# First batch of a fused layer: the work ahead of the first scores in another order, and the second input's root on GpSimd

**Trace summary.** How to read it: one execution, slowest core, us unless ns; L and a number is a source line. 1 busy time by engine, 2 the same in 40 slices (tenths; PEclk the granted TensorE clock), 3 DMA queues, 4 the chain that set the end, 5 groups by cost and what they waited for, 6 DMA issues and landing times.

```text
span 2156.2 us, 67763 instructions
## 1 busy us (share of the span) xinstructions
PE 2096.9 (97%) x25532; PEld 1516.6 (70%) x25532; DVE 1380.8 (64%) x2141; ACT 1447.4 (67%) x1684; POOL 1101.2 (51%) x1064
## 2 busy tenths in 40 slices
PE   7899999999999999999999999999999999999987
PEld 6677676767767677676777767777676776767655
DVE  8566575766757576585666757566585665756644
ACT  4766667676676667667667676766767666675664
POOL 5464464635546354463645646355463544635432
PEclk9999999999999999999999999999999999999999
DMA  6444536455364553635445364553645545364433
GB/s 223 125 144 107 181 93 183 117 132 178 91 190 114 141 164 94 191 105 157 143 115 181 91 177 122 140 172 88 191 119 145 160 98 185 99 183 118 114 96 97
DMA packets 169731, 299.69 MB, mean 139 GB/s; under 512 B 25096, under 2 KB 114888, under 8 KB 157064
## 3 DMA queue, kind: packets, MB, share of 16 engines
q1 hardware_dynamic: 169224, 294.76, 48.2%
q10 hardware_dynamic: 256, 1.05, 0.2%
HBM read 174.63 MB, written 103.25 MB: 129 GB/s over the span
## 4 chain that ended last, share of the span: by engine, by line
PE 75%; DMA 6%; issue 5%; SPq 5%; DVE 4%; ACT 4%; POOL 1%; ACTq 0%; DVEq 0%; POOLq 0%
PE pair L1687 20%; PE pair L1458 18%; PE pair L1670 11%; PE pair L1467 10%; PE pair L1436 6%; PE pair L1450 4%; ACT probs L880 4%; SPq L472 3%; DMA qk_dram<-rot_b 3%; PE pair L1384 3%; DMA recip_rows<-recip_dram 2%; PE pair L1402 1%; DVE rot_b L1106 1%; PE pair L1625 1%; DMA acc_dram<-rs 1%
## 5 line engine op out<-in xcount | busy, mean ns | idle before, releaser
L880 ACT ACTIVATE probs<-pair 128x1024 f32<-128x1024 f32 x1152 | 1140.2, 1029 | 513.8 <-PE pair L1670 511.7
L750 POOL TENSOR_TENSOR h_lo<-h_sq,h_hi 128x512 fp32r<-128x512 f32 x256 | 409.2, 1599 | 476.3 <-DVE h_hi L1188 475.2
L1467 PE MATMUL pair<-wproj_hi,h_hi 64*128 64x256 f32 x2048 | 592.0, 289 | 0.0
L1467 PE MATMUL pair<-wproj_hi,h_lo 64*128 64x256 f32 x2048 | 574.0, 280 | 0.0
L1467 PE MATMUL pair<-wproj_lo,h_hi 64*128 64x256 f32 x2048 | 573.4, 280 | 0.0
L1458 PE MATMUL pair<-xT_hi,wfc_hi 64*128 64x256 f32 x2048 | 550.8, 289 | 11.7 <-POOL h_lo L750 7.2
L758 POOL TENSOR_SCALAR_AFFINE_SELECT probs<-probs 128x512 f32<-128x512 f32 x512 | 374.5, 749 | 352.9 <-ACT probs L880 352.9
L1687 PE MATMUL pair<-probs,v_sb 128*17 128x512 f32 (+3 forms) x6144 | 546.1, 488 | 0.9 <-ACT probs L880 0.9
L1458 PE MATMUL pair<-xT_lo,wfc_hi 64*128 64x256 f32 x2048 | 535.4, 280 | 0.0
L1458 PE MATMUL pair<-xT_hi,wfc_lo 64*128 64x256 f32 x2048 | 534.8, 280 | 0.0
L1670 PE MATMUL pair<-q_ring,k_ring 64*128 64x512 f32 (+3 forms) x3072 | 444.1, 356 | 23.4 <-ACT probs L880 13.9
(11 more groups left out here) (128 smaller groups left out, 2916.7 us busy)
## 6 DMA issues: line engine op xcount, KB each, us to landing
q_ring<-qk_dram SPq DMA_DIRECT2D x382, 128.0 KB
k_ring<-qk_dram SPq DMA_DIRECT2D x378, 128.0 KB
qk_dram<-planes SPq DMA_DIRECT2D x62, 512.0 KB, 2.9
qk_dram<-rot_b SPq DMA_DIRECT2D x62, 512.0 KB, 4.0
xn<-in_x SPq DMA_DIRECT2D x16, 1024.0 KB, 5.6
rs<-in_x SPq DMA_DIRECT2D x64, 256.0 KB, 2.8
acc_dram<-rs SPq DMA_DIRECT2D x64, 256.0 KB, 2.5
attn<-numer SPq DMA_DIRECT2D x256, 64.0 KB, 2.3
```

The lines of the kernel that those rows point to most:

```text
L750: pool.tensor_tensor(h_lo[i % HB][:, :], h_sq[i % HB][:, :], h_hi[i % HB][:, :].bitcast(F32), ALU.subtract).then_inc(h_lo_done, 1)
L880: act.activation(probs[BUFFER[n]][:, 2 * pr:2 * pr + 2, :], pair[m % NSLOT][:, :, :], ACT.Exp, scale=SCALE).then_inc(exp_done, 1)
L1467: return pe.matmul(proj_bank[:, t * D:(t + 1) * D], h[rows, a * T2 + t * P:a * T2 + (t + 1) * P], w[rows, f, :], start=i % ITEMS_OF_GROUP ...
```

**Starting point.**

| | before |
|---|---|
| median of 3 runs | 2158.65 us |
| lowest, highest | 2154.99, 2160.01 us |
| the profiled execution, its time | 2157.99 us |
| its span | 2156.2 us |
| granted TensorE clock, mean | 0.996 |
| TensorE matmul busy | 2096.9 us (97%) |
| VectorE, ScalarE, GpSimd busy | 1380.8, 1447.4, 1101.2 us |
| TensorE busy in 0 to 10 us, 10 to 20, 20 to 30 | 2.87, 8.55, 9.68 us |
| TensorE busy in 30 to 40 us, 40 to 50, 50 to 60 | 6.55, 9.60, 5.30 us |
| TensorE busy in 60 to 70 us, 70 to 80 | 10.00, 9.59 us |

**Computes.**

```python
xn = layernorm(x)                                   # over 256 channels
# attention, 16 heads of 16, causal, rotary positions
Q, K, V = xn @ Wq.T + bq, xn @ Wk.T + bk, xn @ Wv.T + bv
Q, K = rope(Q, pos), rope(K, pos)                   # pairs (even, odd) of channels
w = softmax(where(causal, Q @ K.T / 4, -1e9))
att = (w @ V) @ Wo.T + bo
# MLP, 1024 hidden units, then five steps of a spiking neuron
h = square(relu(xn @ W_fc.T))
y = h @ W_proj.T
for _ in range(5):
    reset = mem > 1
    mem = 0.9 * mem + y - reset
    spikes += mem > 1
out = x + att + spikes / 5
```

**Patch.** VectorE clears `pv_bank` at its very start and no longer behind `bound`. It rotates unit 2 ahead of the low part of unit 0, unit 3 ahead of the low part of unit 1, and replicates the bias between units 1 and 2. The steps of the hidden items and `bound` stand in another order. ScalarE loads the table of Exp in the middle of the opening and no longer at its end, leaves hidden item 1 to VectorE, and issues 6 ring transfers instead of 8; the other 2 go to SyncE, which also interleaves the stores of the units otherwise. GpSimd adds unit 2 ahead of part 1 of the low projection weight. The reciprocal root of the variance of the second input moves from ScalarE (Sqrt) and VectorE to GpSimd (a power). On TensorE the product of the bias stands behind turn 3 instead of turn 7.

```diff
--- before.py
+++ after.py
@@ -187,8 +187,8 @@
 
 
 
-FIRST_TURNS, ON_SCALAR = 12, 3
-WARM_UP, NORMS_BEHIND, BIAS_BEHIND = 24, 5, 7
+FIRST_TURNS = 12
+WARM_UP, NORMS_BEHIND, BIAS_BEHIND = 24, 5, 3
 VALUES_FIRST = {(0, 0): (0, 0), (0, 1): (0, 1), (0, 3): (1, 0), (0, 4): (1, 1), (1, 0): (2, 0), (1, 1): (2, 1),
                 (1, 3): (3, 0), (1, 4): (3, 1)}
 TAKE_V_FIRST = {(0, 3): (0,), (1, 0): (1,), (1, 3): (2,), (1, 4): (3,)}
@@ -417,7 +417,7 @@
 
             return halves_before(b, again) + g - (1 if final else 0)
 
-        FIRST_PARTS_Q, FIRST_PARTS_K = ((0, 0), (1, 0)), ((0, 0), (1, 1), (2, 0))
+        FIRST_PARTS_Q, FIRST_PARTS_K = ((0, 0), (1, 0), (2, 1)), ((0, 0), (1, 1), (2, 0))
 
         def first_ring(eng, dst, is_k, part, lo):
 
@@ -560,7 +560,7 @@
             def opening():
                 alone(sp, xT_ps, 4)
                 sp.dma_start(xn[:, :, :], rows(x, 1)).then_inc(x_in, 16)
-                for u, lo in ((0, 0), (0, 1), (1, 0), (1, 1), (2, 0), (2, 1), (3, 0), (3, 1)):
+                for u, lo in ((0, 0), (1, 0), (0, 1), (2, 0), (1, 1), (3, 0), (2, 1), (3, 1)):
                     first_store(u, lo)
                 for u in range(2):
                     alone(sp, first_out[u], 2 * 16)
@@ -705,7 +705,7 @@
 
             def root(xb):
 
-                base = (xb - 2) * LN_OPS
+                base = (xb - 1) * LN_OPS
                 pool.wait_ge(var_done, xb + 1)
                 chained(pool.tensor_tensor(ln_a[:, :], var[:, :], neg_half[:, :], ALU.pow))
                 pool.wait_ge(ln_step, base + 1)
@@ -763,12 +763,15 @@
                 low_proj(0)
                 sum_qk(0, 0, first_rot, first_rot_b)
                 sum_qk(0, 1, first_rot, first_rot_b)
+                sum_qk(0, 2, first_rot, first_rot_b)
                 low_proj(1)
-                sum_qk(0, 2, first_rot, first_rot_b)
+                h_low(0, 0)
                 low_proj(2)
-                h_low(0, 0)
                 low_proj(3)
-                for i in range(1, NFT):
+                for i in range(1, 5):
+                    h_low(0, i)
+                root(1)
+                for i in range(5, NFT):
                     h_low(0, i)
 
             def interval(b, att, last, more, norm, final=False, again=False):
@@ -892,6 +895,7 @@
             def first_hidden(i):
 
                 sq, hi = h_sq[i % HB][:, :], h_hi[i % HB][:, :]
+                act.wait_ge(h_hi_done, i)
                 act.wait_ge(relu_done, i + 1)
                 act.activation(sq, sq, ACT.Square).then_inc(sq_h, 1)
                 act.wait_ge(sq_h, i + 1)
@@ -915,33 +919,29 @@
                 high_weight(2)
                 high_weight(3)
                 high_weight(1)
+                load_table(ACT.Exp)
                 first_plane(0)
                 first_square(0)
                 first_plane(1)
                 first_square(1)
+                first_plane(2)
                 first_rectify(0)
                 first_hidden(0)
-                first_plane(2)
+                first_plane(3)
+                first_rectify(1)
                 first_square(2)
-                first_plane(3)
                 first_square(3)
-                first_rectify(1)
-                first_hidden(1)
                 first_rectify(2)
                 first_hidden(2)
-                first_rectify(3)
-                first_rectify(4)
+                for i in range(3, 6):
+                    first_rectify(i)
                 for s in planes_out:
                     act.wait_ge(s, 4 * 16)
                 act.wait_ge(cleared, 4)
                 for part, lo in FIRST_PARTS_K:
                     first_ring(act, k_ring, 1, part, lo)
-                first_rectify(5)
-                first_ring(act, q_ring, 0, 2, 1)
-                root_of_variance(1)
-                first_rectify(6)
-                first_rectify(7)
-                load_table(ACT.Exp)
+                for i in range(6, NFT):
+                    first_rectify(i)
 
             def interval(b, att, last, more, norm, final=False, again=False):
                 nb = b + 1
@@ -1187,6 +1187,11 @@
                 dve.wait_ge(sq_h, item + i + 1)
                 dve.tensor_copy(hi, sq).then_inc(h_hi_done, 1)
 
+            def first_activate(i):
+
+                dve.wait_ge(h_hi_done, i)
+                activate_h(0, i)
+
             def spikes(half, added, a, s, biased=None):
 
                 base = (half * 2 + a) * STEPS
@@ -1235,33 +1240,33 @@
                 low_fc(1)
                 dve.wait_ge(table_in, 16)
                 dve.wait_ge(consts_done, 2)
-                for u in range(4):
+                for u in range(2):
                     first_rotate(u, 0)
                     first_rotate(u, 1)
-                    if u in (1, 2):
-                        first_low(u - 1)
+                replicate_bias()
+                first_rotate(2, 0)
+                first_rotate(2, 1)
+                first_low(0)
+                first_rotate(3, 0)
+                first_rotate(3, 1)
                 first_sum(3)
+                first_low(1)
                 first_low(2)
                 first_low(3)
-                bound(0, first_norm_bank)
-                replicate_bias()
-                dve.memset(pv_bank, 0.0).then_inc(cleared, 1)
-                dve.wait_ge(h_hi_done, ON_SCALAR)
-                activate_h(0, 3)
+                first_activate(1)
                 low_weight(1)
                 whole_bias()
+                bound(0, first_norm_bank)
+                first_activate(3)
+                first_activate(4)
                 for t in range(NT):
                     statistics(1, t)
                 variance(1)
-                activate_h(0, 4)
-                first_root(1)
-                activate_h(0, 5)
+                first_activate(5)
+                first_activate(6)
                 take_y(ITEMS_OF_GROUP, 0)
-                activate_h(0, 6)
-                for t in range(0, 4):
-                    normalise(1, t)
-                activate_h(0, 7)
-                for t in range(4, NT):
+                first_activate(7)
+                for t in range(NT):
                     normalise(1, t)
 
             def interval(b, att, last, more, norm, final=False, again=False):
@@ -1351,6 +1356,7 @@
                 for n in range(4):
                     finish(b, n, end_bank)
 
+            dve.memset(pv_bank, 0.0).then_inc(cleared, 1)
             dve.memset(q_ring[:, :, :, :].bitcast(F32), 0.0).then_inc(cleared, 1)
 
             opening()
@@ -1712,6 +1718,7 @@
                     if t == NORMS_BEHIND:
                         norms(0, first_norm_bank, first_squares)
                     if t == BIAS_BEHIND:
+                        pe.wait_ge(rot_done, 4)
                         pe.wait_ge(wo_in, 16)
                         pe.wait_ge(bias_rep, KD)
                         split_product(bias_bank, [(bv_rep[:, k, :], wo_sb[:, k, :]) for k in range(KD)]
```

**Outcome.** The edit hardly moved the run time (-0.14%).

The changed kernel takes 2155.97 us (median of 20 runs, 2152.10 to 2158.78) against 2158.47 us before (20 runs): 0.9986 of it, 95% interval 0.9980 to 0.9992. The ratio is worth 3.0 us (the two medians lie 2.5 us apart). That is inside the predicted range, but little more than half of the 5.2 us forecast, and inside 0.2%.

The account below looks back on a forecast made before the run. In the opening of batch 0 TensorE was taken as bounded by what others deliver. First scores 5.7 us earlier, less up to 0.5 us for the memset, gave about 5.2 us less: 2153.4 us, range 2149.5 to 2158.0.

Parts of the forecast that it names:

- The ring transfers would start once the memset no longer gates them: Opening of batch 0: key transfers start near 45 us, before 47.26, set by hidden item 5; six issues at 0.9 us.
- The addition of unit 2 would start 3 us earlier: Opening of batch 0, GpSimd: the change starts the addition of unit 2 some 3 us earlier.
- The last low part would end near 37.5 us, and `bound` start near 41: Opening of batch 0: last low part near 37.5 us, before 41.0; `bound` near 41, before 43.8.
- TensorE's first wait would shrink by 2 us: Opening of batch 0: wait shrinks about 2 us; turns end near 52.7, before 55.0; last item rectified near 53.2, before 55.8.
- the way to a slower kernel: VectorE with hidden item 1 and GpSimd with the root starve TensorE's turns and first interval: 2161 us; over 0.2% slower: 0.04.
- First scores at 53.8 instead of 59.5 us: Opening of batch 0, TensorE: first scores come near 53.8 us instead of 59.5, 5.7 us earlier.
- The early memset would take back up to 0.5 us: VectorE's start: the memset, 0.48 us, delays the statistics and takes back up to 0.5 us of the gain.
- The root on GpSimd: Opening of batch 0: the root on GpSimd, ahead of hidden items 5 to 7, had no term in the sum.
- What the opening gains would pass to the end: Behind the first scores TensorE is almost always busy, so what the opening gains should pass to the end.

**Why the prediction had the time and not the reason.**

The main cause of the measured 3.0 us (0.9986, 0.9980 to 0.9992) is that the change puts eight more instructions early on GpSimd's list: the root of the second input, six operations and two semaphore instructions. Late in the run, in the second-last interval, GpSimd stands at a fixed place of its list for a wait that no semaphore explains: 2.85 us in the trace of the kernel before, in the middle of another root at 1983 us. TensorE then waits 3.0 us for a hidden item, and in this trace runs at the lower clock for 6.8 us behind it. With eight instructions more the place falls on an instruction that GpSimd idles 2.3 us for anyway. Eight tiny memsets added to GpSimd in the kernel before, and nothing else, took 0.9979 of its time (0.9970 to 0.9989); six of them, with which the place falls on masks that have nothing to wait for, took 1.0000 (0.9991 to 1.0009). Four kernels beside the one before leave the place exposed and took 0.9997 to 1.0000; five, the changed one among them, hide it behind the idle time and took 0.9979 to 0.9988 (one more, with other gains beside it, 0.9962).

- The ring transfers would start once the memset no longer gates them: failed. I put their start near 45 us, behind hidden item 5, whose buffer TensorE must free. The dependence was right, the time was not: item 5 was rectified at 50.4 us and the key transfers began at 50.5, later than the 47.3 us of before, where they stood ahead of that item. With the transfers put back ahead of item 5 in the changed kernel they began at 46.3, the first exponential at 57.7 instead of 60.6, and the kernel took 0.9962 (0.9950 to 0.9974) of before. The issues themselves were dearer in the forecast than measured: six took 4.0 us, not 5.4.
- The addition of unit 2 would start 3 us earlier: failed. It started at 30.25 us, before at 30.98, as the copy of the bias now stands ahead of unit 2's rotation and took 2.65 us.
- The last low part would end near 37.5 us, and `bound` start near 41: failed. They came at 41.5 and 44.5. VectorE came 0.6 us late out of the statistics (its early memset), replicated the bias in 2.65 us instead of 0.46 while GpSimd ran an addition, and its last two low parts took 4.5 us as before, again beside GpSimd. The forecast named none of this.
- TensorE's first wait would shrink by 2 us, its turns end near 52.7, and the last item be rectified by 53.2: failed. The wait shrank by 1.0 us, and a new one of 2.7 us arose: hidden item 2 on ScalarE now waits for item 1 on VectorE, which stands behind all the low parts (3.33 us idle). The turns ended at 57.0 and the last item was rectified by 57.7 (before 55.8). I had named this only as the way to a slower kernel.
- First scores at 53.8 instead of 59.5 us, 5.7 us gained: failed. They started at 59.95, and the first exponential moved from 60.4 to 60.6. This is the term that carried the whole forecast, and nothing of it came: the changed kernel with the root put back, which keeps the new order, took 0.9997 (0.9988 to 1.0006).
- The early memset would take back up to 0.5 us: right in size. The statistics began 0.6 us later, at 5.71 instead of 5.12 us.
- The root on GpSimd was given no gain of its own. None shows as work, but its instructions carry the result: with the root alone moved the kernel took 0.9985 (0.9976 to 0.9994).
- What the opening gains would pass to the end: borne out by the times, as the changed kernel with the key transfers ahead of item 5 took 0.9962 of before against 0.9986, though of the two single traces only 1.4 of 3.6 us were left at the end.

That the time lay in the range is luck: a forecast gain did not come, and another came that nobody had looked for.

What stays open: first, how long the wait is from one execution to the next. With six memsets added, and nothing that hides the place, three traces of three kernels show 1.1, 1.6 and 4.8 us. The two short ones cost TensorE at most 0.2 us and are the fastest executions of their kernels; the long one cost 2.6 us. That most executions have a long one is what the medians speak for, and no trace shows it.

Second, that the wait is for code is inferred. For it speak that it stands ahead of one fixed number in the list (behind 1,980 executed instructions of GpSimd in all five traces that show it), that it moves up the program by as many instructions as are added ahead of it, and that the queue q14, whose packets are of kind instruction, moves nothing between 260 and 1950 us of the kernel before, while three of its packets fall into 1982 to 1986 us:

```profile
q14 instruction: 3, 0.02, 1.7%
```

In the trace with the gap of 4.77 us it has one packet in 1977 to 1982 us, begun at 1980.0, 1.9 us ahead of the instruction that ends the gap. The view does not say for which engine a packet is.

The Trainium skill, page "Runtime: NRT & Kernel Launch", section "Instruction fetch mechanics", says that each engine's list is loaded in blocks of 256 instructions ahead of its execution, and that crossing into a block is mostly hidden. The first half would give such fixed places. If the wait is such a crossing, it was not hidden on GpSimd in these traces (2.85, 3.23 and 4.77 us). But 325 is not the first number behind a multiple of 256, and no run shows where the blocks begin. The same section says that a taken branch breaks the sequential loading, and a loop of thirteen rounds does end ahead of the place; no run here tests that. Nor was it tried why the wait varies, or whether 0.9979 with eight memsets and 0.9986 with the change really differ.

**What to carry to other kernels.**

When a change moves the time and the stretch that it acts on has not moved, set the two traces side by side by an event of each round before looking for a story there, and look for gaps on any engine that have no releaser ("issue"), or whose releaser is done too early to explain them. If there is one, test its place with instructions that do nothing, counted with the semaphore instructions: here the root had been counted as six instructions and was eight, and a test with six instead of eight gave the opposite answer. And a transfer behind a step whose buffer another engine must free starts with that step, not when its data are ready: put the issue ahead of it.

**What the runs showed of the hardware.**

- GpSimd stood 2.85, 3.23 and 4.77 us ahead of one instruction late in the run, with no semaphore to wait for. Which instruction it was went by how many stood ahead: 1,980 in each trace, with 2,085 and 2,091 in all.
- In the kernel before a wait of 3.0 us on TensorE was followed by 6.8 us at the lower granted clock (0.50). Behind waits of 2.5 and 2.6 us at the same item, in two other kernels, the clock stayed at 1.00.
- Two operations of 128x128 that replicate the bias on VectorE (TENSOR_SCALAR), 0.46 us together in the kernel before, took 2.65 us in the changed one, beside an addition on GpSimd.
